# DIEN recommender forward pass: the last recurrent stage takes its gate biases from TensorE instead of from per-partition operands

## The chip, the cores and the metric

The kernel runs on one core of a Trainium2 chip. The metric is the device time of one execution in microseconds (us); the time given for a kernel is the median of its runs. Engines are named as in the profile: PE (TensorE matmul), PEld (TensorE weight load), DVE (VectorE), ACT (ScalarE), POOL (GpSimd), SP (SyncE, which issues DMAs).

## The reference, cut to what matters

A batch of 256 users has histories of up to 200 items. A GRU runs over each history, an attention network scores its outputs against a target item, a softmax turns the scores into weights, and a second GRU whose update gate is scaled by that weight (an AUGRU) runs over the GRU's outputs. Its last state goes with other features through a batch norm and three dense layers. One AUGRU step, with D = 64:

```
i_r, i_z, i_n = split(x @ wih.T + bih);   h_r, h_z, h_n = split(h @ whh.T + bhh)
r = sigmoid(i_r + h_r)
z = a * sigmoid(i_z + h_z)
n = tanh(i_n + r * h_n)
h = (1 - z) * h + z * n          (kept where the history has ended)
```

So each step needs four bias vectors: the sum of both biases for r, the sum for z, that of the input side for n, and that of the state side for n, which is inside the product with r.

## The kernel before, in words

The users are sorted by length into four groups of 64. The features lie on partitions: two recurrences of 64 features fill the 128 partitions, and one or two groups of 64 users fill 64 or 128 columns of `state`. Time runs in bodies of UN = 8 steps. A body has a `Phase`, which says which recurrences it runs in its column blocks: `GG` (GRU on both partition halves), `AG` (AUGRU and GRU), `AA` (AUGRU on both). The phases follow each other in `run`: ALONE (64 columns), SOFT_1, MIX_2, SOFT_2, MIX_3, SOFT_3, MIX_4, SOFT_4 and at last REST, whose two blocks are both AA, so that one instruction covers 128 columns. REST has no attention work and no gathers. Here it has 11 bodies, 88 steps.

Each engine runs its own program over the same steps, and they meet in semaphores. One step u of REST is:

- PE waits for `keep_ok` and adds minus W_r times `keep_t` to `bank_r`, waits for `v_ok` and adds W_r times `v_t` (`r_mm`), waits for `state_ok` and adds the state's share to the right part of `bank_n` (`n_mm`) and to `bank_z` (`z_mm`); all by `add_state` (L644). Then it seeds banks for the next pair of steps with the inputs' share, 256 columns at a time, by `seed` (L638): in even steps `bank_z`; in odd steps, after `r_ok`, `bank_r` and then the left part of `bank_n`. `bank_z` and `bank_n` are doubled, `bank_r` is not.
- ACT computes `r_t` (L944) as soon as `r_mm` is there and `z_t` (L949) after `z_mm`, both as sigmoids with a column of `bias_col` as bias operand, and then `n_t` as a tanh without a bias operand (L957) after `pre_ok`.
- DVE computes in this order, on an in-order queue: `m_t` = (h_n + bias) * r (L1164, after `r_ok` and `n_mm`), `bank_n` += `m_t` + bias (L1170), `az_t` = z * a (L1177, after `z_ok`; the weights a are in `mult`), `keep_t` = (az - 1) * h (L1181), `v_t` = az * n (L1191, after `n_ok`), `state` = v - keep (L1198). L1164 and L1170 take a column of `bias_col` as scalar operand.

A matmul of f32 operands is two instruction pairs on PE (a weight load and a matmul each), so that one call is "x2" in the trace. `start` of a bank's first matmul makes later ones add to it.

Before the loop DVE fills constants (L1040 to L1072) and loads the group lengths (`Plan`). In the first body, PE's `target_queries` (L696 to L704) waits for the target rows and prepares the attention query, ACT copies it (`target_copies`), and DVE's `query_part` adds a bias (L1077).

Of the kernel before, what the change touches and what calls it, by code (L numbers as in the profile page):

```python
# [8 lines left out]
BF16 = mybir.dt.bfloat16  # L9
# [10 lines left out]
P = 128  # L20
# [62 lines left out]
def build_dien(nc, lens_row, lens_col, ints, dense, emb, gate_w, gate_b, att_w1, att_b1, att_w2, att_b2,  # L83
# [3 lines left out]
    with ctx:  # L87
# [50 lines left out]
        minus_r = sb("minus_r", [P, 3, P])  # L138
        gb_col = sb("gb_col", [P, 18])
        bias_col = sb("bias_col", [P, 12])  # L140

        aw1 = sb("aw1", [P, 4, P])
        ab1 = sb("ab1", [P, 1])
# [98 lines left out]
        s_exp = sem("s_exp")  # L242
        s_prob = sem("s_prob")
        s_pt = sem("s_pt")
        s_ptc = sem("s_ptc")
        s_pd = [sem(f"s_pd{g}") for g in range(NG)]
        s_low = sem("s_low")
# [334 lines left out]
        def _(pe):  # L582
# [32 lines left out]
            def use_of(key, body, n0, n1):  # L615
# [10 lines left out]
                    return n0 + 2, ((4, n0 + 2), (5, n0 + 2))  # L626
                return n1 + 1, ((6, n1 + 1), (7, n1 + 1))

            def seed(to, phase, g, x_of):

                for n, (mode, at, width) in enumerate(phase.parts):
                    out_ = to[:, 0:2 * phase.width]
                    if width < phase.width:
                        out_ = out_.rearrange("p (t c) -> p t c", t=2)[:, :, at:at + width]
                    x = x_of(phase.width)
                    if width < phase.width:
                        x = x.rearrange("p (t c) -> p t c", t=2)[:, :, at:at + width]
                    mm(out_, gw[:, 6 * mode + g, :], x, start=n == 0, stop=True, skip_group_check=True)  # L638

            def add_state(to, off, phase, u, w_of, h):  # L640

# [54 lines left out]
            def target_queries():  # L696

                pe.wait_ge(s_target, 64)
                pe.wait_ge(s_feat, 1)
                nc.tensor.transpose(bank_1[:, 0:P], target[:, :, :].rearrange("p c d -> p (c d)"),  # L700
                                    ident[:, :]).then_inc(s_query, 1)
                pe.wait_ge(s_qcopy, 5)
                mm(bank_2[:, 0:4 * S], aw1[:, 0, :], query[:, :, :].rearrange("p k d -> p (k d)"), start=True,
                   stop=True).then_inc(s_hq, 1)  # L704
# [19 lines left out]
            def one(phase, body, nxt=None):  # L724
# [9 lines left out]
                for u in range(UN):  # L734
# [26 lines left out]
                    if u % 2 == 0:  # L761
                        width = phase.att_before if u == 0 else phase.att
                        if u == 2 and phase is ALONE_FIRST:
                            pe.wait_ge(s_hqs, 1)
                        if u == 0 and width:
                            att_layer2(2, width, m - 1)
                        if width:
                            att_layer1(p, width, m)
                        if u == UN - 2:
                            first_filed(phase, body, n0, n1)  # L770
                            if phase is MIX_3:
                                pe.wait_ge(s_filed["x4"], n1 * 2 + 1)
                        seed(bank_z[1 - q], into, Z_, x_of)
                    else:
                        width = phase.att_before if u == 1 else phase.att
                        pe.wait_ge(r_ok, t1)
                        seed(bank_r, into, R_, x_of)
                        seed(bank_n[1 - q], into, N_, x_of)
                        if width and u < UN - 1:
                            if u == 3 and phase.att_before:  # L780
                                pe.wait_ge(s_sc, body + 1)
                            att_layer2(p, width, m)
# [45 lines left out]
        def _(act):  # L828
# [100 lines left out]
            def one(phase, body, nxt=None):  # L929
# [9 lines left out]
                for u in range(UN):  # L939
# [1 line left out]
                    lo = u % 2 * w  # L941
                    act.wait_ge(r_mm, t1)
                    for mode, at, width in phase.parts:
                        last = A(r_t[:, at:at + width], bank_r[:, lo + at:lo + at + width], ACT.Sigmoid,  # L944
                                 bias=bias(mode, R_))
                    last.then_inc(r_ok, 1)
                    act.wait_ge(z_mm, t1)
                    for mode, at, width in phase.parts:
                        last = A(z_t[:, at:at + width], bank_z[q][:, lo + at:lo + at + width], ACT.Sigmoid,  # L949
                                 bias=bias(mode, Z_))  # L950
                    last.then_inc(z_ok, 1)
                    if u % 2:
                        width = phase.att_before if u == 1 else phase.att
# [27 lines left out]
        def _(dve):  # L981
# [92 lines left out]
            plan = Plan(dve)  # L1074
            e = plan.e

            def query_part():  # L1077

                dve.wait_ge(s_hq, 1)
                v.tensor_scalar(hq[:, :, :].rearrange("p k d -> p (k d)"), bank_2[:, 0:4 * S], ab1[:, :], None,  # L1080
                                ALU.add).then_inc(s_hqs, 1)
# [66 lines left out]
            def one(phase, body, nxt=None):  # L1148
# [8 lines left out]
                for u in range(UN):  # L1157
# [2 lines left out]
                    before, after = state[:, (u + UN - 1) % UN, 0:w], state[:, u, 0:w]  # L1160
                    dve.wait_ge(r_ok, t1)
                    dve.wait_ge(n_mm, t1)
                    for mode, at, width in phase.parts:
                        last = v.scalar_tensor_tensor(m_t[:, at:at + width], bank_n[q][:, hn + at:hn + at + width],  # L1164
                                                      bias(mode, HN_), r_t[:, at:at + width], ALU.add, ALU.mult)
                    last.then_inc(mul_ok, 1)
                    dve.wait_ge(mul_ok, t1)
                    for mode, at, width in phase.parts:
                        to = bank_n[q][:, lo + at:lo + at + width]
                        last = v.scalar_tensor_tensor(to, m_t[:, at:at + width], bias(mode, N_), to, ALU.add, ALU.add)  # L1170
# [176 lines left out]
```

## Time and profile before

| | us |
|---|---|
| median of 3 runs | 1081.17 |
| lowest, highest | 1079.91, 1084.33 |
| profiled execution, device time | 1086.5 |
| profiled execution, span from first to last instruction | 1084.8 |
| REST in it, first to last `r_t` (87 step intervals) | 848.80 to 1066.88 |

Busy shares of the span: PE 89%, PEld 76%, DVE 69%, ACT 49%, POOL 51%. The share of busy time is a mean over unlike stages; PE's matmuls overlap each other, so that its busy time is no bound by itself. In the timeline a row gives start, duration, engine, line, operation, the tile written and read, and in square brackets the idle time of that engine before it with what ended it.

### The profile page before, as it was taken

To read this page: it belongs to the slowest core of one execution; us is meant where nothing else is said; L and a number is where in the kernel's file an instruction comes from. 1 tells how busy PE (TensorE), PEld (TensorE's weight loads), DVE (VectorE), ACT (ScalarE), POOL (GpSimd) and SP (SyncE) were. 2 spreads that over 40 slices of the span, in tenths; PEclk is the share of its full clock that TensorE was granted. 3 is DMA by queue.
4 is the path that set the end of the run, shared out by engine and by line. 5 is a ranking of instruction groups with operands and counts; after the bars stand their busy time and mean duration, and the time that the engine had idled before them with its cause. 6 is when DMAs were issued, how large, how long until landed. Compare 5 with 4: busy or idle time off the path is not lost.

```text
span 1084.8 us, 24292 instructions
## 1 busy us (share of the span) xinstructions
PE 968.0 (89%) x6041; PEld 825.7 (76%) x6041; DVE 752.3 (69%) x2915; ACT 536.1 (49%) x1687; POOL 549.8 (51%) x684
## 2 busy tenths in 40 slices
PE   4699999999999999989999998999798877878776
PEld 2698888888888888878888877887687655656554
DVE  7557676676766766768888876887655566666665
ACT  7345555555555555555555544554444334444442
POOL 5777777777767777666777474774610000000000
PEclk9579999999999999999999998999987899999998
DMA  4111111111111111111111111212341110010010
GB/s 128 18 23 27 31 26 26 31 27 26 31 29 27 27 28 29 26 24 35 31 32 30 30 29 35 38 32 41 28 25 25 24 39 19 19 39 19 19 39 0
DMA packets 103326, 32.84 MB, mean 30 GB/s; under 512 B 92979, under 2 KB 102644, under 8 KB 103284
## 3 DMA queue, kind: packets, MB, share of 16 engines
q1 hardware_dynamic: 86004, 23.49, 10.4%
q0 software_dynamic: 17280, 8.88, 6.6%
q8 instruction: 16, 0.26, 0.1%
q14 instruction: 26, 0.21, 0.1%
HBM read 21.10 MB, written 0.73 MB: 20 GB/s over the span
## 4 chain that ended last, share of the span: by engine, by line
PE 62%; DVE 17%; issue 7%; ACT 6%; POOL 3%; DMA 2%; DVEq 1%; POOLq 0%; SPq 0%; ACTq 0%
PE bank_r L644 22%; PE bank_n L644 6%; PE bank_z L644 5%; PE bank L664 5%; PE bank_r L638 5%; DVE m_t L1164 5%; ACT r_t L944 4%; PE bank L657 4%; PE bank L658 4%; PE bank_z L638 4%; DVE keep_t L1181 3%; PE bank_n L638 3%; DVE az_t L1177 3%; DVE bank_n L1170 3%; POOL fetched L491 3%
## 5 line engine op out<-in xcount | busy, mean ns | idle before, releaser
L491 POOL DMA_INDIRECT fetched<-emb,stage_idx x520 | 496.4, 955 | 154.2 <-issue 139.2
L944 ACT ACTIVATE r_t<-bank_r,bias_col 128x64 f32<-128x64 f32 (+1 forms) x432 | 144.7, 339 | 345.6 <-PE bank_r L644 345.4
L1164 DVE SCALAR_TENSOR_TENSOR m_t<-bank_n,bias_col,r_t 128x64 f32<-128x64 f32 (+1 forms) x432 | 134.3, 314 | 222.1 <-ACT r_t L944 185.2
L644 PE MATMUL bank_r<-keep_t,minus_r 128*128 128x64 f32 (+1 forms) x864 | 184.3, 300 | 78.7 <-DVE keep_t L1181 76.6
L644 PEld LDWEIGHTS bank_r<-keep_t,minus_r 128*128 128x128 f32 x864 | 135.2, 197 | 149.8 <-DVE keep_t L1181 141.9
L644 PE MATMUL bank_n<-state,gw 128*128 128x64 f32 (+1 forms) x864 | 187.9, 304 | 0.0
L949 ACT ACTIVATE z_t<-bank_z,bias_col 128x64 f32<-128x64 f32 (+1 forms) x432 | 144.8, 339 | 75.1 <-PE bank_z L644 65.0
L644 PE MATMUL bank_r<-v_t,gw 128*128 128x64 f32 (+1 forms) x864 | 178.5, 293 | 1.4 <-DVE v_t L1194 0.2
L644 PE MATMUL bank_z<-state,gw 128*128 128x64 f32 (+1 forms) x864 | 169.7, 282 | 0.0
L1170 DVE SCALAR_TENSOR_TENSOR bank_n<-m_t,bias_col,bank_n 128x64 f32<-128x64 f32 (+1 forms) x432 | 136.7, 320 | 14.9
L957 ACT ACTIVATE n_t<-bank_n 128x128 f32<-128x128 f32 (+1 forms) x416 | 104.8, 252 | 84.4 <-DVE bank_n L1170 81.0
L644 PEld LDWEIGHTS bank_r<-v_t,gw 128*128 128x128 f32 x864 | 134.8, 198 | 13.4 <-DVE v_t L1191 7.7
L644 PEld LDWEIGHTS bank_z<-state,gw 128*128 128x128 f32 x864 | 135.1, 199 | 0.0
L644 PEld LDWEIGHTS bank_n<-state,gw 128*128 128x128 f32 x864 | 133.6, 197 | 1.7 <-DVE state L1198 0.2
L638 PE MATMUL bank_r<-ring,gw 128*128 (+1 forms) x434 | 128.3, 382 | 1.0 <-ACT ring L863 0.9
L1198 DVE TENSOR_TENSOR state<-v_t,keep_t 128x128 f32<-128x128 f32 (+1 forms) x416 | 108.7, 261 | 14.7 <-DVE v_t L1191 0.4
L638 PE MATMUL bank_n<-ring,gw 128*128 (+1 forms) x434 | 107.6, 334 | 0.0
L638 PE MATMUL bank_z<-ring,gw 128*128 (+1 forms) x434 | 107.3, 333 | 0.0
L664 PE MATMUL bank<-att,aw 128*128 128x128 f32 (+1 forms) x320 | 84.5, 347 | 0.1
L638 PEld LDWEIGHTS bank_r<-ring,gw 128*128 128x128 f32 x434 | 67.0, 196 | 19.8 <-ACT r_t L944 4.1
L657 PE MATMUL bank<-state,aw 128*128 128x128 f32 (+1 forms) x320 | 81.3, 337 | 0.0
L638 PEld LDWEIGHTS bank_n<-ring,gw 128*128 128x128 f32 x434 | 76.1, 199 | 5.6
(156 smaller groups left out, 1085.9 us busy)
## 6 DMA issues: line engine op xcount, KB each, us to landing
ring<-state SPq DMA_DIRECT2D x160, 64.0 KB
mult<-att_dram SPq DMA_DIRECT2D x72, 128.0 KB, 3.1
fetched<-emb,stage_idx POOLq DMA_INDIRECT x520, 2.3
gw<-gate_w SPq DMA_DIRECT2D x1, 768.0 KB, 5.2
aw<-att_w SPq DMA_DIRECT2D x2, 256.0 KB, 3.6
att_dram<-ring SPq DMA_DIRECT2D x4, 128.0 KB
ring<-ints SPq DMA_DIRECT2D x1, 411.0 KB, 3.7
gw<-gate_w SPq DMA_DIRECT2D x2, 192.0 KB, 5.3
```

The source lines that it names most:

```text
L491: return nc.gpsimd.indirect_dma_start(out=dst, out_offset=None, in_=emb[:, :], in_offset=bass.IndirectOffsetOnAxis(ap=idx, axis=0))
L638: mm(out_, gw[:, 6 * mode + g, :], x, start=n == 0, stop=True, skip_group_check=True)
L644: last = mm(to[:, lo:lo + width], w_of(mode), h[:, at:at + width], start=False, stop=True, skip_group_check=True)
L657: mm(bank_1[:, 0:2 * width], aw1[:, 1, :], pair_of_states(p, width), start=True, stop=False)
L658: mm(bank_1[:, 0:2 * width], aw1[:, 3, :], qh[:, p % 2, 0:2 * width], start=False, stop=True).then_inc(s_l1, 1)
L664: mm(bank_2[:, 0:2 * width], aw2[:, p, :], att1[:, 0:2 * width], start=p == 0, stop=p == 3, skip_group_check=True).then_inc(s_l2, 1)
L944: last = A(r_t[:, at:at + width], bank_r[:, lo + at:lo + at + width], ACT.Sigmoid, bias=bias(mode, R_))
L949: last = A(z_t[:, at:at + width], bank_z[q][:, lo + at:lo + at + width], ACT.Sigmoid, bias=bias(mode, Z_))
L957: A(n_t[:, 0:w], bank_n[q][:, lo:lo + w], ACT.Tanh).then_inc(n_ok, 1)
L1164: last = v.scalar_tensor_tensor(m_t[:, at:at + width], bank_n[q][:, hn + at:hn + at + width], bias(mode, HN_), r_t[:, at:at + width], ALU. ...
L1170: last = v.scalar_tensor_tensor(to, m_t[:, at:at + width], bias(mode, N_), to, ALU.add, ALU.add)
L1198: v.tensor_tensor(after, v_t[:, 0:w], keep_t[:, 0:w], ALU.subtract).then_inc(state_ok, 1)
```

## The change

In REST the four AA biases are added by PE. On DVE a setup behind the other constants splits the four bias columns into three bf16 parts each (part, rest, part of the rest ...) into `part_col`; `pick` is a bf16 matrix that is 1 in three rows for each of the four biases and 0 elsewhere. In `target_queries` PE transposes `part_col` (f32) into the free right part of `bank_1`, and `query_part` copies that to `bias_t` (bf16). A matmul of `bias_t` with a slice of `pick` then gives a bias in every column, in f32 in the bank.

In REST, and in the last two steps of SOFT_4 that seed for it, `bank_r` and `bank_z` begin with such a matmul of 256 columns, and their seeds add to it. `bank_n` (both halves, input side and state side) begins with one of 512 columns in the even steps, behind the seed of `bank_z`; its seed in the odd step adds to it. ACT's two sigmoids lose the bias operand, and DVE's two `scalar_tensor_tensor` become `tensor_tensor` (multiply, then add). All other phases keep theirs.

```diff
+            def begin_with_bias(to, g, n):
+                k = {R_: 0, Z_: 1, N_: 2}[g]
+                mm(to[:, 0:n * 2 * P], bias_t[:, :], pick[:, k:k + n, :].rearrange("p k d -> p (k d)"), start=True,
+                   stop=True, skip_group_check=True)
             def seed(to, phase, g, x_of):
+                biased = phase is REST
+                if biased and g != N_:
+                    begin_with_bias(to, g, 1)
...
-                    mm(out_, gw[:, 6 * mode + g, :], x, start=n == 0, stop=True, skip_group_check=True)
+                    mm(out_, gw[:, 6 * mode + g, :], x, start=n == 0 and not biased, stop=True,
+                       skip_group_check=True)
...
                 pe.wait_ge(s_feat, 1)
+                pe.wait_ge(s_parts, 1)
+                nc.tensor.transpose(bank_1[:, P:2 * P], part_col[:, :, :].rearrange("p k d -> p (k d)"),
+                                    ident[:, :]).then_inc(s_partt, 1)
...
                             pe.wait_ge(s_hqs, 1)
+                            pe.wait_ge(s_parts, 2)
...
                         seed(bank_z[1 - q], into, Z_, x_of)
+                        if into is REST:
+                            begin_with_bias(bank_n[1 - q], N_, 2)
...
+                        if phase is REST:
+                            last = A(r_t[:, at:at + width], x, ACT.Sigmoid)
+                        else:
+                            last = A(r_t[:, at:at + width], x, ACT.Sigmoid, bias=bias(mode, R_))
...
+                        if phase is REST:
+                            last = A(z_t[:, at:at + width], x, ACT.Sigmoid)
...
+            v.memset(pick[:, :, :], 0.0)
+            link(v.memset(part_col[:, :, :], 0.0))
+            for k in range(4):
+                last = v.memset(pick[k * E:k * E + 3, k, :], 1.0)
+            left = bias_col[:, 4 * AA:4 * AA + 4]
+            for part in range(3):
+                link(v.tensor_copy(part_b[:, :], left))
+                last = v.tensor_copy(part_col[:, :, part], part_b[:, :])
+                if part < 2:
+                    link(last)
+                    link(v.tensor_tensor(left_b[:, :], left, part_col[:, :, part], ALU.subtract))
+                    left = left_b[:, :]
+            last.then_inc(s_parts, 1)
             def query_part():
+                dve.wait_ge(s_partt, 1)
+                v.tensor_copy(bias_t[:, :], bank_1[:, P:2 * P]).then_inc(s_parts, 1)
...
+                    if phase is REST:
+                        to = bank_n[q][:, lo:lo + w]
+                        v.tensor_tensor(m_t[:, :], bank_n[q][:, hn:hn + w], r_t[:, :], ALU.mult).then_inc(mul_ok, 1)
+                        dve.wait_ge(mul_ok, t1)
+                        last = v.tensor_tensor(to, m_t[:, :], to, ALU.add)
```

## Rows read from the trace of the kernel before

**Rows 1.** Stretches (us; busy us of PE, PEld, DVE, ACT, POOL; granted clock; DMA; GB/s).

```profile
829.00:849.50 20.50, 18.39 (x77) 16.82 (x78) 8.90 (x37) 4.78 (x20) 0.00 (x0) 0.51 0.05 12
848.80:1066.90 218.10, 173.08 (x958) 130.08 (x958) 146.58 (x522) 88.18 (x262) 0.00 (x0) 1.00 0.12 27
```

**Rows 2.** Groups of instructions by line, 848.5 to 1068 us (REST): count, busy us, mean ns.

```profile
L949 ACT ACTIVATE z_t<-bank_z,bias_col 128x128 f32<-128x128 f32 x88 | 32.4, 368 | 14.3 <-PE bank_z L644 14.3
L944 ACT ACTIVATE r_t<-bank_r,bias_col 128x128 f32<-128x128 f32 x88 | 32.4, 368 | 91.1 <-PE bank_r L644 91.1
L1170 DVE SCALAR_TENSOR_TENSOR bank_n<-m_t,bias_col,bank_n 128x128 f32<-128x128 f32 x88 | 31.3, 356 | 3.1
L1164 DVE SCALAR_TENSOR_TENSOR m_t<-bank_n,bias_col,r_t 128x128 f32<-128x128 f32 x88 | 30.8, 350 | 63.9 <-ACT r_t L944 62.2 <-PE bank_n L644 1.7
...
L957 ACT ACTIVATE n_t<-bank_n 128x128 f32<-128x128 f32 x87 | 24.2, 278 | 27.5 <-DVE bank_n L1170 27.4
```

**Rows 3.** Groups by line and shape over the whole span, ACT and DVE.

```profile
L915 ACT ACTIVATE att<-bank 128x128 f32<-128x128 f32 x108 | 29.1, 270 | 0.0
...
L919 ACT ACTIVATE att<-bank,ab 128x128 f32<-128x128 f32 x27 | 9.9, 367 | 10.2 <-PE bank L664 10.2
...
L1103 DVE TENSOR_TENSOR bank<-bank,hq 128x128 f32<-128x128 f32 x108 | 31.5, 291 | 0.4 <-PE bank L658 0.3
...
L1064 DVE MEMSET state<- 128x1024 f32 x1 | 0.9, 912 | 0.2 <-issue 0.2
```

**Rows 4.** Timeline of an odd step of REST and of the even one behind it.

```profile
961.72 0.37 ACT L944 ACTIVATE r_t<-bank_r,bias_col 128x128 f32<-128x128 f32 x1 [1.01 <-PE bank_r L644]
...
962.12 0.35 DVE L1164 SCALAR_TENSOR_TENSOR m_t<-bank_n,bias_col,r_t 128x128 f32<-128x128 f32 x1 [0.68 <-ACT r_t L944]
...
962.13 0.70 PE L638 MATMUL bank_r<-ring,gw 128*128 x2
962.24 0.37 ACT L949 ACTIVATE z_t<-bank_z,bias_col 128x128 f32<-128x128 f32 x1 [0.16 <-PE bank_z L644]
...
962.50 0.36 DVE L1170 SCALAR_TENSOR_TENSOR bank_n<-m_t,bias_col,bank_n 128x128 f32<-128x128 f32 x1
962.67 0.59 PE L638 MATMUL bank_n<-ring,gw 128*128 x2
962.76 0.28 DVE L1177 TENSOR_TENSOR az_t<-z_t,mult 128x128 f32<-128x128 f32 x1
...
963.09 0.29 DVE L1181 SCALAR_TENSOR_TENSOR keep_t<-az_t,state 128x128 f32<-128x128 f32 x1
963.29 0.28 DVE L1191 TENSOR_TENSOR v_t<-az_t,n_t 128x128 f32<-128x128 f32 x1
...
963.43 0.49 PE L644 MATMUL bank_r<-keep_t,minus_r 128*128 128x128 f32 x2 [0.17 <-DVE keep_t L1181]
...
964.51 0.60 PE L638 MATMUL bank_z<-ring,gw 128*128 x2
...
965.90 0.38 PE L644 MATMUL bank_r<-keep_t,minus_r 128*128 128x128 f32 x1 [0.80 <-DVE keep_t L1181]
```

**Rows 5.** Timeline of two steps before REST: `z_t`, then `az_t`.

```profile
834.41 0.52 ACT L949 ACTIVATE z_t<-bank_z,bias_col 128x64 f32<-128x64 f32 x2 [1.19 <-PE bank_z L644]
...
835.08 0.29 DVE L1177 TENSOR_TENSOR az_t<-z_t,mult 128x128 f32<-128x128 f32 x1 [0.45 <-ACT z_t L949]
```

**Rows 6.** Timeline of a body's first step (u = 0) in REST.

```profile
869.59 0.35 DVE L1164 SCALAR_TENSOR_TENSOR m_t<-bank_n,bias_col,r_t 128x128 f32<-128x128 f32 x1 [1.02 <-ACT r_t L944]
```

**Rows 7.** Timeline of SOFT_4: PE behind the seed in its next to last step.

```profile
841.57 1.12 PE L644 MATMUL bank_r<-keep_t,minus_r 128*128 128x64 f32 x4 [0.41 <-DVE keep_t L1181]
```

**Rows 8.** Timeline of the first body, PE.

```profile
35.43 0.48 PE L700 MATMUL bank<-ident,target 128*128 128x128 f32 x1
...
44.64 0.47 PE L611 MATMUL turn_bank<-ident,fetched 128*128 128x128 f32 x1 [3.72 <-DMA fetched<-emb,stage_idx]
...
54.97 0.47 PE L611 MATMUL turn_bank<-ident,fetched 128*128 128x128 f32 x1 [0.69 <-DMA fetched<-emb,stage_idx]
```

More of the change, by code:

```diff
@@ L140, in build_dien @@
         bias_col = sb("bias_col", [P, 12])
+        part_col = sb("part_col", [P, 4, E])
+        part_b = sb("part_b", [P, 4], BF16)
+        left_b = sb("left_b", [P, 4])
+        bias_t = sb("bias_t", [P, P], BF16)
+        pick = sb("pick", [P, 4, 2 * P], BF16)
         aw1 = sb("aw1", [P, 4, P])
@@ L244, in build_dien @@
         s_pt = sem("s_pt")
+        s_parts = sem("s_parts")
+        s_partt = sem("s_partt")
         s_ptc = sem("s_ptc")
@@ L943, in one @@
                     for mode, at, width in phase.parts:
-                        last = A(r_t[:, at:at + width], bank_r[:, lo + at:lo + at + width], ACT.Sigmoid,
-                                 bias=bias(mode, R_))
+                        x = bank_r[:, lo + at:lo + at + width]
+                        if phase is REST:
+                            last = A(r_t[:, at:at + width], x, ACT.Sigmoid)
+                        else:
+                            last = A(r_t[:, at:at + width], x, ACT.Sigmoid, bias=bias(mode, R_))
                     last.then_inc(r_ok, 1)
@@ L948, in one @@
                     for mode, at, width in phase.parts:
-                        last = A(z_t[:, at:at + width], bank_z[q][:, lo + at:lo + at + width], ACT.Sigmoid,
-                                 bias=bias(mode, Z_))
+                        x = bank_z[q][:, lo + at:lo + at + width]
+                        if phase is REST:
+                            last = A(z_t[:, at:at + width], x, ACT.Sigmoid)
+                        else:
+                            last = A(z_t[:, at:at + width], x, ACT.Sigmoid, bias=bias(mode, Z_))
                     last.then_inc(z_ok, 1)
@@ L1162, in one @@
                     dve.wait_ge(n_mm, t1)
[L1163 to L1170, printed above, removed]
+                    if phase is REST:
[3 more added lines that the diff above has]
+                        last = v.tensor_tensor(to, m_t[:, :], to, ALU.add)
+                    else:
+                        for mode, at, width in phase.parts:
+                            last = v.scalar_tensor_tensor(m_t[:, at:at + width],
+                                                          bank_n[q][:, hn + at:hn + at + width], bias(mode, HN_),
+                                                          r_t[:, at:at + width], ALU.add, ALU.mult)
+                        last.then_inc(mul_ok, 1)
+                        dve.wait_ge(mul_ok, t1)
+                        for mode, at, width in phase.parts:
+                            to = bank_n[q][:, lo + at:lo + at + width]
+                            last = v.scalar_tensor_tensor(to, m_t[:, at:at + width], bias(mode, N_), to, ALU.add,
+                                                          ALU.add)
                     last.then_inc(pre_ok, 1)
```

## The prediction

> **What bounds the kernel now.** I first read the table of stretches for the last stage: 218.1 us of the span, clock at 1.00 (its upper level, 2.4 GHz), PE 79% busy, DVE 67%, ACT 40% [rows 1]. No engine is full, so the stage is a loop of waits, and the timeline of one step has to say which. PE idles before the `keep_t` matmul in every step, 0.17 us in the odd one and 0.80 us in the even one, ended by DVE both times; from one such matmul to the next is 965.90 - 963.43 = 2.47 us [rows 4]. Inside the step two arms run from `state` and `v_t` back to `az_t`:
>
> - The r arm: `r_t` 961.72 to 962.09, `m_t` 962.12, `bank_n` 962.50, and then `az_t` at 962.76, which stands behind `bank_n` on DVE's queue and begins 0.10 us before that row ends at 962.86.
> - The z arm: `z_t` waits for PE (0.16 us idle, ended by `bank_z`), runs 962.24 to 962.61, and `az_t` may follow.
>
> From `az_t` on both share `keep_t` (963.09), `v_t` (963.29) and PE. In the trace the r arm looks like the one that ends last, since `r_t` waits 91.1 us for PE and `m_t` 62.2 us for `r_t` [rows 2]. But how early could `az_t` be? In a step before this stage, where it visibly waits for `z_t` (0.45 us idle), it starts at 835.08, and the second of the two `z_t` ends at 834.93: 0.15 us from end to start [rows 5]. In the last stage that distance is 962.76 - 962.61 = 0.15 us as well [rows 4]. So the z arm is level with the r arm: its slack is what the rounding hides, about 0.01 us.
>
> **The change part by part.**
>
> *The four operand columns.* `r_t` and `z_t` take 368 ns, `n_t`, of the same shape and without the column, 278 ns [rows 2]; the attention's two relus of that shape say the same, 367 ns with and 270 ns without [rows 3]. So each sigmoid should lose 0.09 us. No row has a sigmoid without the column; the bounds are 0 and 0.10, and I take 0.09 from the nearest row. The Trainium skill, "ScalarE: Activation LUTs" (What ACT_TABLE_LOAD costs), says that every function runs at the same rate and that one such pointer operand adds about 93 ns. The rows here agree with the second (90 and 97 ns); the first speaks for carrying the tanh's row over to the sigmoid and keeps rival 2 small. By its figure the sum below would be 0.2 us larger. On DVE, `m_t` takes 350 and `bank_n` 356 ns [rows 2]; a `tensor_tensor` with one operand in PSUM takes 291 ns at this width [rows 3]. That is 0.06 and 0.065 us less (bounds: 0 and 0.07).
>
> *What reaches the step.* The r arm becomes shorter by 0.09 + 0.06 + 0.065 = 0.21 us. The z arm loses only the 0.09 of `z_t`: its start is set by PE, whose chain from `state` to `z_mm` is not touched, and ACT is free long before (`r_t` would end at 962.00, `z_t` starts at 962.24). New `az_t`: 962.24 + 0.28 + 0.15 = 962.67, against 962.76 - 0.21 = 962.55 by the r arm. So what is late next is `z_t`, and a step gains 0.09 plus the slack of 0.01, 0.10 us, half of what was taken out. The third way, through `n_t`: `bank_n` ends about 962.65, `n_t` 0.31 us later, and `v_t` could start at 963.00; behind `keep_t` it starts at 963.19. That one has room.
>
> The first step of a body differs: `m_t` has 1.02 us idle before it [rows 6] against 0.68 us in the others [rows 4], and 0.34 us of it is DVE's own loop and register work, not `r_t`. There the shorter sigmoids don't show, and the shorter `m_t` does: 0.06 us (bounds 0 and 0.12).
>
> 11 bodies have 88 steps [rows 2]: 77 x 0.10 + 10 x 0.06 (the very first is below) = 7.7 + 0.6 = 8.3 us.
>
> *The bias matmuls.* PE gets 256 columns in an odd step and 256 + 512 in an even one, 44 times each. No row shows a bf16 matmul. An f32 call of 256 columns is two passes (x2), and the seed of `bank_n` begins 0.54 us after that of `bank_r`, of which about 0.11 is the first pass behind a wait [rows 4]: 0.43 us for the call, 0.21 for a pass. I take one pass, 0.21 us, bounds 0.05 and 0.43. The cover: a seed's record still runs 0.16 us when the next begins (962.83 against 962.67), so the 0.17 us idle of an odd step are 0.33 us of room; `r_ok` and `keep_ok` both come about 0.1 us earlier, which leaves it there. 0.21 fits. In the even step 0.80 + 0.16 - 0.10 = 0.86 us of room stand against 3 x 0.21 = 0.63, and that is why it matters that the bias of `bank_n` is in the even step: in the odd one it would need 0.63 of 0.33. Cost 0; without the cover every us of it would be on the path. By the Trainium skill, "TensorE: Matmul & The Clock Gate" (Back-to-back issue gap), 256 columns would be some 0.11 us, an estimate, and the sum would be the same.
>
> *The way in.* The last two steps of SOFT_4 seed with bias too, at a clock of 0.51 (near the lower level, 1.2 GHz) [rows 1], where a pass of 256 columns costs about 0.43. PE's idle time before `keep_t` there is 0.41 us [rows 7]; 3 x 0.43 = 1.3 less that is 0.9 at worst, and 0 at a quarter of the price. The last step has no idle time to speak of and adds 0.1 to 0.4. I take 0.5 us for both, bounds 0.1 and 1.3.
>
> *The setup.* A memset of 128x1024 takes 0.91 us [rows 3], and `pick` has 1024 columns; with the other memset, four of 256 columns (a quarter each) and eight small instructions in a chain, each below the 0.29 us of a 128-column operation [rows 3] (2.3 us at most, 1.5 taken), it makes 0.9 + 0.2 + 0.9 + 1.5 = 3.5 us on DVE, before the first `m_t`. PE waits for it (`s_parts`) in front of the target transposes, which stood at 35.43 [rows 8], and what is queued behind is everything of PE's second step; I expect them some 3.2 us later. All of it lands in PE's wait for the gathers, 3.72 us before 44.64, and what is left over in the next one, 0.69 us before 54.97 [rows 8]. POOL's gathers wait for none of it. Cost 0, bounds 0 and 1.5; if the cover were gone it is 3.2 us. The copy into `bias_t` stands in the same shadow.
>
> The sum: 8.3 - 0.5 = 7.8 us less. The profiled execution has 1086.5 us and would have 1078.7. It lies 5.3 us above the median of the runs, 1081.17, and the stage is the same in both as far as a profile can say, so I take the sum off the median: 1073.4 us.
>
> **The rivals.**
>
> 1. *All of the r arm reaches the end.* If `az_t` were not held by `z_t`, the step would lose up to 0.21 us: 77 x 0.21 + 10 x 0.12 - 0.5 = 16.9, 1064.3 us. For it: the chain of waits runs through `r_t`. Against it: the 0.15 us of [rows 5].
> 2. *A shorter cover for `az_t`.* Should the sigmoid keep its 368 ns, the step gains 0.01: 0.8 + 0.6 - 0.5, 1080.3 us. The same order of time follows if DVE's `tensor_tensor` lets the next instruction start only at its end: `az_t` begins 0.10 us before the end of `bank_n` now [rows 4], and without that overlap would be at 962.65 + 0.04 or later, a gain of 0.07 at most: 1075.7 us. The Trainium skill, "VectorE: DVE Perf Modes" (The DRAIN you can't avoid), has such a flush behind every operation, though it lets an operation that is not held start earlier; the row contradicts the flush for the operation with a scalar column.
> 3. *PE becomes the bound, slower.* If a bias matmul costs as much as an f32 one, 0.43 us per 256 columns, the odd step is 0.43 - 0.33 = 0.10 late and the even one 1.29 - 0.86 = 0.43, less the gain of 0.10 each: 0.33 x 44 = +14.5 us, with 2 on the way in 1097 us. It decides from about 0.35 us per 256 columns, where (3 x 0.35 - 0.86) + (0.35 - 0.33) eats the 0.20 us of a pair. For it: nothing but that no row has the type, or a change of type between weights. Against: one pass instead of two.
> 4. *The setup shows.* With the gains as forecast and 3.2 us not hidden, 1076.6 us.
>
> **How the numbers follow.** Forecast 0.66, with its own range of 1069 to 1077; rival 1 0.10, rival 2 0.12, rival 3 0.06, rival 4 0.06. About 0.5% (5.4 us) is what a measurement can tell from no change, so faster ends at 1075.8. Faster: 0.9 of the forecast, rival 1, a third of rivals 2 and 4, 0.75. Slower: rival 3 and a little for the start, 0.06. Same: 0.19. The range 1065 to 1080 takes in nearly all of rivals 1, 2 and 4.
>
> **What would show it.** In the changed profile: sigmoids of REST at 278 ns and its two `tensor_tensor` near 291; steps of 2.37 us instead of 2.47 (2.26 speaks for rival 1); `az_t` with a short idle time ended by `z_t`, 0.15 us behind its end; PE still idle before `keep_t` in both steps (none there speaks for rival 3); the first turns still at 44.6 and 55.0. The prediction is wrong if the step changes by other than 0.07 to 0.13 us, or if the difference arises outside the last stage.

## The result, and the profile after

The changed kernel takes 1071.12 us in the median of 6 runs (1068.93 to 1073.75), the kernel before 1080.91 us in the 6 runs beside them: a ratio of 0.9905, with a 95% interval of 0.9879 to 0.9931. That is 9.8 us less, by the interval 7.5 to 13.1; forecast were 7.8 us. Timed again later, the ratio was 0.9913 (0.9880 to 0.9946).

The profiled execution has 1069.65 us of device time and a span of 1067.9, against 1086.5 and 1084.8 before. These 16.9 us must not all be read as the change's. From the first to the last `r_t` of REST it is 841.56 to 1051.16, 209.61 us instead of 218.08: 8.47 us. The other 8.4 us lie outside REST, where the profiled spans of all kernels below differ by up to 12 us in no order of the changes (column "rest" in the table of the experiments).

The table of stretches of the changed kernel, for the way in and for REST; the columns are those of [rows 1].

```profile
821.50:842.20 20.70, 18.55 (x79) 17.06 (x81) 8.85 (x37) 4.85 (x21) 0.00 (x0) 0.51 0.05 12
841.50:1051.20 209.70, 179.74 (x1068) 139.53 (x1089) 140.14 (x522) 72.53 (x262) 0.00 (x0) 1.00 0.12 28
```

ACT lost 15.7 us of work in REST and DVE 6.4, PE gained 6.7 by the records that it has (all of it at the upper level), and the stage became 8.4 us shorter. The clock is the same in both stretches as in [rows 1], so the difference is not one of clock.

The groups by line of the changed kernel in 841 to 1052.5 us: count, busy us, mean ns, then the idle time before them.

```profile
L661 PE MATMUL bank_r<-keep_t,minus_r 128*128 128x128 f32 x175 | 42.9, 327 | 29.9 <-DVE keep_t L1235 23.9
...
L1213 DVE TENSOR_TENSOR bank_n<-m_t,bank_n 128x128 f32<-128x128 f32 x88 | 26.0, 295 | 3.0
...
L1211 DVE TENSOR_TENSOR m_t<-bank_n,r_t 128x128 f32<-128x128 f32 x88 | 25.7, 292 | 61.8 <-ACT r_t L969 59.3 <-PE bank_n L661 2.5
...
L969 ACT ACTIVATE r_t<-bank_r 128x128 f32<-128x128 f32 x88 | 24.5, 278 | 94.9 <-PE bank_r L661 94.9
L977 ACT ACTIVATE z_t<-bank_z 128x128 f32<-128x128 f32 x88 | 24.4, 278 | 22.6 <-PE bank_z L661 22.6
...
L639 PE MATMUL bank_r<-pick,bias_t 128*128 128x256 bf16 x44 | 12.4, 283 | 0.0
L639 PE MATMUL bank_z<-pick,bias_t 128*128 128x256 bf16 x44 | 12.1, 274 | 0.0
L639 PE MATMUL bank_n<-pick,bias_t 128*128 128x512 bf16 x22 | 8.3, 379 | 0.0
```

Against [rows 2], the sigmoids went from 368 to 278 ns, `m_t` from 350 to 292, `bank_n` from 356 to 295. PE still idles before the `keep_t` matmuls, 0.14 us in an odd step and 0.37 us in an even one, so it did not become the bound. (The 29.9 us of the row are too many: of the 44 bias matmuls on `bank_n` 22 have no record in the trace, and their time counts there as idle.)

The timeline of an odd step and the even one behind it in the changed kernel, to be read beside [rows 4]:

```profile
945.28 0.47 PE L661 MATMUL bank_n<-state,gw 128*128 128x128 f32 x2
...
945.48 0.28 ACT L969 ACTIVATE r_t<-bank_r 128x128 f32<-128x128 f32 x1 [1.06 <-PE bank_r L661]
...
945.81 0.28 PE L639 MATMUL bank_r<-pick,bias_t 128*128 128x256 bf16 x1
...
945.85 0.29 DVE L1211 TENSOR_TENSOR m_t<-bank_n,r_t 128x128 f32<-128x128 f32 x1 [0.65 <-ACT r_t L969]
945.93 0.60 PE L654 MATMUL bank_r<-ring,gw 128*128 x2
946.01 0.28 ACT L977 ACTIVATE z_t<-bank_z 128x128 f32<-128x128 f32 x1 [0.25 <-PE bank_z L661]
...
946.18 0.29 DVE L1213 TENSOR_TENSOR bank_n<-m_t,bank_n 128x128 f32<-128x128 f32 x1
946.37 0.59 PE L654 MATMUL bank_n<-ring,gw 128*128 x2
946.43 0.29 DVE L1231 TENSOR_TENSOR az_t<-z_t,mult 128x128 f32<-128x128 f32 x1
...
947.10 0.49 PE L661 MATMUL bank_r<-keep_t,minus_r 128*128 128x128 f32 x2
...
948.18 0.27 PE L639 MATMUL bank_z<-pick,bias_t 128*128 128x256 bf16 x1
...
948.72 0.38 PE L639 MATMUL bank_n<-pick,bias_t 128*128 128x512 bf16 x1
...
949.47 0.49 PE L661 MATMUL bank_r<-keep_t,minus_r 128*128 128x128 f32 x2 [0.37 <-DVE keep_t L1235]
```

From one `keep_t` matmul to the next it is 949.47 - 947.10 = 2.37 us. `z_t` ends at 946.29 and `az_t` starts 0.14 us later. `m_t` no longer starts right behind `r_t`: `r_t` ends at 945.76 and `m_t` starts 0.10 us later, where it had been 0.03 us in [rows 4], although the view still names `r_t` as the one that ended the idle time. In the trace, DVE's wait for `n_mm` (the state's share of `bank_n` on PE, L661) ends at 945.81, behind `r_t`'s end. This is a third arm that the prediction did not have.

### The profile page after: what moved, and what is told of

Read it like the earlier page. It is cut to its first block, busy times and chain, and to the rows that moved or that the text cites. A ratio compares the mean times of both kernels' runs of the same rounds, so it can differ in the third digit from the quotient of the medians.

```text
span 1067.9 us, 24557 instructions
## 1 busy us (share of the span) xinstructions
PE 963.4 (90%) x6154; PEld 823.8 (77%) x6177; DVE 748.5 (70%) x2930; ACT 520.8 (49%) x1687; POOL 549.7 (51%) x684
## 4 chain that ended last, share of the span: by engine, by line
PE 64%; DVE 17%; issue 7%; ACT 3%; POOL 3%; DMA 2%; DVEq 1%; POOLq 0%; SPq 0%; ACTq 0%
PE bank_r L661 22%; PE bank_n L661 9%; PE bank_z L661 5%; PE bank L681 5%; PE bank_r L654 5%; PE bank L674 4%; PE bank L675 4%; PE bank_z L654 3%; DVE keep_t L1235 3%; DVE az_t L1231 3%; PE bank_n L654 3%; POOL fetched L498 3%; DVE m_t L1211 2%; DVE m_t L1216 2%; ACT r_t L971 2%
## 5 line engine op out<-in xcount | busy, mean ns | idle before, releaser
L661 PE MATMUL bank_r<-keep_t,minus_r 128*128 128x64 f32 (+1 forms) x864 | 181.9, 296 | 64.2 <-DVE keep_t L1235 56.0
L661 PEld LDWEIGHTS bank_r<-keep_t,minus_r 128*128 128x128 f32 x864 | 132.6, 194 | 134.3 <-DVE keep_t L1235 125.3
L971 ACT ACTIVATE r_t<-bank_r,bias_col 128x64 f32<-128x64 f32 (+1 forms) x344 | 112.4, 331 | 244.5 <-PE bank_r L661 241.7
L1216 DVE SCALAR_TENSOR_TENSOR m_t<-bank_n,bias_col,r_t 128x64 f32<-128x64 f32 (+1 forms) x344 | 103.6, 305 | 146.8 <-ACT r_t L971 126.3
L661 PE MATMUL bank_n<-state,gw 128*128 128x64 f32 (+1 forms) x864 | 186.5, 301 | 0.2
L661 PE MATMUL bank_r<-v_t,gw 128*128 128x64 f32 (+1 forms) x864 | 175.9, 289 | 1.6 <-DVE v_t L1248 0.2
L661 PE MATMUL bank_z<-state,gw 128*128 128x64 f32 (+1 forms) x864 | 168.1, 280 | 0.0
L661 PEld LDWEIGHTS bank_r<-v_t,gw 128*128 128x128 f32 x864 | 132.1, 195 | 14.2 <-DVE v_t L1245 8.5
L979 ACT ACTIVATE z_t<-bank_z,bias_col 128x64 f32<-128x64 f32 (+1 forms) x344 | 112.3, 331 | 58.4 <-PE bank_z L661 47.8
L661 PEld LDWEIGHTS bank_z<-state,gw 128*128 128x128 f32 x864 | 133.4, 197 | 0.0
L661 PEld LDWEIGHTS bank_n<-state,gw 128*128 128x128 f32 x864 | 131.2, 193 | 2.3 <-DVE state L1252 0.5
L654 PE MATMUL bank_r<-ring,gw 128*128 (+1 forms) x434 | 123.3, 370 | 1.0 <-ACT ring L886 0.9
L1223 DVE SCALAR_TENSOR_TENSOR bank_n<-m_t,bias_col,bank_n 128x64 f32<-128x64 f32 (+1 forms) x344 | 105.4, 311 | 11.7
```

Of the source, the lines that this page charges most:

```text
L654: mm(out_, gw[:, 6 * mode + g, :], x, start=n == 0 and not biased, stop=True, skip_group_check=True)
L661: last = mm(to[:, lo:lo + width], w_of(mode), h[:, at:at + width], start=False, stop=True, skip_group_check=True)
L971: last = A(r_t[:, at:at + width], x, ACT.Sigmoid, bias=bias(mode, R_))
L979: last = A(z_t[:, at:at + width], x, ACT.Sigmoid, bias=bias(mode, Z_))
```

## The experiments

In all of them a step is the median distance of two `r_t` (first steps of a body, about 0.3 us longer, apart), REST is the time from its first to its last `r_t`, and "rest" is the span of the profiled run less REST. Differences of REST up to 0.4 us say nothing of the change: its very first step takes 2.69 us in "after", where the granted clock rises from 0.50 to 1.00 at 842.3 us, 0.7 us behind the first `r_t`, and 2.28 us in "after, again", where it has already risen.

| kernel | bias by PE | step, us | REST, us | rest, us | ratio to before (95%) |
|---|---|---|---|---|---|
| before | none | 2.467 | 218.08 | 866.7 | 1 |
| after | r, z, n | 2.367 | 209.61 | 858.3 | 0.9905 (0.9879 to 0.9931) |
| setup only | none | 2.467 | 218.28 | 858.7 | 1.0016 (0.9979 to 1.0052) |
| z only | z | 2.467 | 218.00 | 858.0 | 0.9995 (0.9971 to 1.0019) |
| r and n | r, n | 2.459 | 216.19 | 855.7 | 0.9989 (0.9963 to 1.0015) |
| r and z | r, z | 2.44 | 215.82 | 862.3 | 0.9984 (0.9964 to 1.0005) |
| z and n | z, n | 2.367 | 209.60 | 859.9 | single run |
| n in odd steps | r, z, n | 2.367 | 209.13 | 865.6 | single run |
| the same, twice | r, z, n | 2.394 and 2.340 in turn, 2.367 in the mean | 209.40 | 859.2 | single run |
| before, early address | none | 2.467 | 218.09 | 860.1 | single run |
| fixed weights | r, z, n | 2.321 | 205.36 | 858.3 | 0.9888 (0.9854 to 0.9922) |
| after, again | r, z, n | 2.367 | 209.15 | 854.5 | 0.9913 (0.9880 to 0.9946) |
| fixed weights, r operand | z, n | 2.34 to 2.35 | 207.18 | 855.6 | single run |

### One part at a time

Four kernels take the changed one and keep the operand columns of some gates:

```diff
+BY_PE = ()
-                biased = phase is REST
+                biased = phase is REST and g in BY_PE
...
-                        if into is REST:
+                        if into is REST and N_ in BY_PE:
...
-                        if phase is REST:
+                        if phase is REST and R_ in BY_PE:
```

and so on for `z_t` and for DVE's pair. The other three have `(Z_,)`, `(R_, N_)` and `(R_, Z_)` there. Setup alone:

> The setup, the transposes and the copy into bias_t stay, but REST takes all four biases as operands again, as the kernel before does. Theory (the gain is made in the steps of REST alone): step 2.47 us, REST 218 us from its first to its last r_t, and the whole within 2 us of the kernel before, about 1081. Rival (the setup itself helps: PE waits for it in the first body, its work closes up against the gathers, and the clock rises near 50 us instead of 68): REST 218 us as well, but the body that began at 83.7 us begins near 79.3, and the whole is some 4 us shorter, 1077.

Measured: 1079.74 us against 1077.97 (ratio 1.0016, 0.9979 to 1.0052), steps of 2.467. So the setup brings no gain that shows. That its 3.8 us cost nothing the times can't prove, since the interval goes from 2.3 us less to 5.6 us more; the trace says so ("The setup" below). The question behind the rival here was the start of the profiled changed kernel, where the clock rose earlier than before. These are stretches of 56 to 66 us, the granted clock third from the end: of the kernel before,

```profile
56.00:66.00 10.00, 10.00 (x48) 10.00 (x49) 5.18 (x20) 4.24 (x18) 7.84 (x11) 0.50 0.11 19
```

of the changed one,

```profile
56.00:66.00 10.00, 9.79 (x71) 8.68 (x70) 7.18 (x30) 5.81 (x23) 7.85 (x10) 1.00 0.15 27
```

and of the setup alone:

```profile
56.00:66.00 10.00, 10.00 (x50) 9.81 (x50) 5.97 (x24) 4.33 (x18) 7.84 (x11) 0.56 0.15 27
```

The changed kernel ran this stretch at the upper level, the other two at or near the lower one, with the same setup in two of the three. With z and n by PE, which has that setup too, it is 0.50. The early rise is worth 4.4 us where it lasts: the first `r_t` of the third body starts at 78.33 instead of 82.72 us. The second profile of the changed kernel has it as well (78.27); all the other kernels here have not (81.65 to 83.21), though most of them start with the same instructions. What decides it is open; it is not the setup by itself.

The bias of z alone:

> Only the bias of z comes from PE; r_t, m_t and bank_n keep their operand columns. Theory (two arms, level in the kernel before: the r arm through r_t, m_t, bank_n and the z arm through z_t): the r arm is untouched and holds the step at 2.466 us, z_t 278 ns, REST 218 us, no gain from it. Rival (the z arm alone was the bound): step 2.37 us, REST 209.6 us, the whole 8 us shorter than the kernel with the setup alone.

Measured: 2.467 us per step, REST 218.00, ratio 0.9995. `z_t` at 277 ns is worth nothing while `r_t` still has its column.

The biases of r and n alone:

> The biases of r and of the candidate come from PE (r_t 278 ns, m_t and bank_n 291 to 295 ns); z_t keeps its operand column and 368 ns. Theory (two level arms): the z arm holds the step, which loses only its slack of 0.01 to 0.02 us: 2.45 us, REST 216.5 to 217.5 us, the whole 1 us less than with the setup alone. Rival (the r arm, on which the chain of waits runs, is the bound): 2.26 us a step, REST near 200 us, 16 us less.

Measured: 2.459 us per step, REST 216.19, ratio 0.9989. All that the r arm lost bought 0.008 us per step, the slack that the prediction put at 0.01; then `z_t` with its column decides, as the distance from its end to `az_t` shows, 0.14 us:

```profile
950.28 0.37 ACT L980 ACTIVATE z_t<-bank_z,bias_col 128x128 f32<-128x128 f32 x1 [0.25 <-PE bank_z L662]
...
950.79 0.29 DVE L1232 TENSOR_TENSOR az_t<-z_t,mult 128x128 f32<-128x128 f32 x1
```

The steps of both came as expected (REST of "r and n" is 0.3 us below its range), and they show that the two arms were level.

The biases of r and z alone:

> The biases of r and z come from PE, so that both sigmoids take 278 ns; m_t and bank_n stay scalar_tensor_tensor with their columns (350 and 356 ns), and PE has no 512-column matmul. Theory (two level arms): both become shorter by 0.09 us, so the step is 2.375 us, within 0.01 of the whole change: the candidate's half of it buys next to nothing. REST 210 to 210.5 us. Rival (each removed column counts): the step is 2.42 us, half way, REST 214 us.

Measured: 2.44 us per step, REST 215.82, ratio 0.9984. Neither number that was expected: the theory's 2.375 is missed by far, and the rival's 2.42 too. The 0.09 us that `r_t` lost are worth 0.03 in the step. The timeline of this kernel says where the rest went:

```profile
950.92 0.47 PE L662 MATMUL bank_n<-state,gw 128*128 128x128 f32 x2
951.12 0.28 ACT L970 ACTIVATE r_t<-bank_r 128x128 f32<-128x128 f32 x1 [1.01 <-PE bank_r L662]
...
951.49 0.35 DVE L1217 SCALAR_TENSOR_TENSOR m_t<-bank_n,bias_col,r_t 128x128 f32<-128x128 f32 x1 [0.65 <-ACT r_t L970]
...
951.65 0.28 ACT L978 ACTIVATE z_t<-bank_z 128x128 f32<-128x128 f32 x1 [0.25 <-PE bank_z L662]
951.88 0.36 DVE L1224 SCALAR_TENSOR_TENSOR bank_n<-m_t,bias_col,bank_n 128x128 f32<-128x128 f32 x1
```

`r_t` ends at 951.395 and the second pass on `bank_n` at 951.386, by the trace's finer times. `m_t` starts 0.107 us behind the latter. With the column `r_t` ended at 962.08 and `m_t` followed 0.034 us later [rows 4]. The ends of PE's rows are modelled, but DVE's own waits say the same: the one for `n_mm` ends at 951.449 here, behind `r_t`, and at 962.042 in the kernel before, ahead of `r_t`'s end at 962.082. So `m_t` has two inputs that come nearly together, and a shorter `r_t` only hands the wait over to PE's `bank_n`.

From this came a theory of three arms, and a forecast that follows from it: r by PE should be worth nothing in the whole change. The kernel has `BY_PE = (Z_, N_)`:

> The biases of z and of the candidate come from PE; r_t keeps its operand column (368 ns) and PE has no bias matmul in the odd steps. Theory (three arms end at az_t: z through z_t; r through r_t and the two DVE operations; and n, from the matmul of bank_n through the same two, which lets m_t start only 0.10 us behind a short r_t): m_t starts 0.03 us behind r_t's end, the r arm is 2.34 to 2.35 us, the z arm 2.37 us holds the step, which is that of the whole change, 2.367 us, REST 209 to 210 us. Rival (two arms, r_t's column worth its 0.09 us): the same start of m_t, but a step of 2.37 to 2.40 us; a step of 2.44 or more would throw out both.

Measured: steps of 2.367 us and REST of 209.60, the changed kernel's to 0.01 us. Of the four operand columns that the change takes away, that of r does nothing there.

### Where the bias of the candidate stands

The change puts it into the even steps. Here it goes ahead of its own seed in the odd one:

```diff
                         seed(bank_z[1 - q], into, Z_, x_of)
-                        if into is REST:
-                            begin_with_bias(bank_n[1 - q], N_, 2)
...
                         seed(bank_r, into, R_, x_of)
+                        if into is REST:
+                            for _ in range(1):
+                                begin_with_bias(bank_n[1 - q], N_, 2)
                         seed(bank_n[1 - q], into, N_, x_of)
```

> The 512-column bias matmul of bank_n stands in the odd steps, in front of the seed of bank_n, instead of in the even ones. Theory (a bf16 matmul costs 0.11 us per 256 columns; PE has about 0.30 us of room ahead of the keep_t matmul in an odd step): 0.22 us fit, steps stay 2.367 us, odd and even alike, PE's idle time before keep_t in odd steps falls to near 0. Rival (the price of the prediction, 0.21 us per 256 columns, 0.43 for this one): odd steps are 0.13 us or more longer, 2.50, REST 215 us.

Measured: 2.367 us per step and REST of 209.13. The odd step carries 768 columns of bias and loses nothing. Next, the same matmul twice, `range(2)` (the second begins the bank anew):

> As the one before, but the 512-column matmul is issued twice in a row (the second overwrites the first with the same values). Theory (room 0.30 us, 0.215 us each): 0.43 us overrun the room by about 0.13, odd steps near 2.50 us, even steps 2.367, REST 215 us. Rival (the matmuls or the change of weights cost more than 0.22 us each): odd steps 2.6 us or more; (less): no change.

Measured: REST of 209.40, a pair of steps 4.734 us as before. That is a miss of the theory; "no change" was a rival. The timeline shows why, an odd step of this kernel (of the two bias matmuls the first has no record here):

```profile
946.10 0.38 PE L639 MATMUL bank_n<-pick,bias_t 128*128 128x512 bf16 x1
...
946.32 0.59 PE L654 MATMUL bank_n<-ring,gw 128*128 x2
...
946.75 0.38 PE L661 MATMUL bank_r<-keep_t,minus_r 128*128 128x128 f32 x2
946.80 0.29 DVE L1253 TENSOR_TENSOR state<-v_t,keep_t 128x128 f32<-128x128 f32 x1
...
947.19 0.44 PE L661 MATMUL bank_n<-state,gw 128*128 128x128 f32 x2
...
947.39 0.28 ACT L970 ACTIVATE r_t<-bank_r 128x128 f32<-128x128 f32 x1 [1.09 <-PE bank_r L661]
947.47 0.39 PE L661 MATMUL bank_z<-state,gw 128*128 128x128 f32 x2
```

512 columns take 0.22 us of PE (946.10 to 946.32), half of what the prediction set. The `keep_t` matmul has no idle time before it any more and stands 0.13 us late against `state`, and the next `r_t` 0.03 us: the distances of `r_t` alternate between 2.394 and 2.340 us. But PE's matmul on `bank_z`, on which `z_t` hangs, starts 0.67 us behind `state`, no later than the 0.68 us of the changed kernel (947.28 to 947.96), because it could not start before `state` anyway. PE's idle time before `keep_t` was therefore not the whole room: behind it, up to the matmuls on `state`, comes a second one. The two matmuls are not free on the way in: the last step of SOFT_4, at a clock of 0.51, takes 6.19 us from `r_t` to `r_t` here and 5.33 us in the changed kernel.

### What holds the z arm

Between the end of `z_t` and the start of `az_t` stand 0.14 us in every kernel where the z arm decides (median 0.141 in "r and n" and in the changed one). In the trace DVE does a register operation there, 0.057 us, that computes the address of the weights for this step and waits for `z_t`; `az_t` starts 0.104 us behind its start. First I tried to have the address early, in the kernel before:

```diff
+                    weights_at = None
+                    if phase.aug:
+                        weights_at = dve.snap(limited(flip + u * P, 0, (2 * UN - 1) * P))
                     dve.wait_ge(r_ok, t1)
...
-                        v.tensor_tensor(share, z_t[:, :], multf[:, bass.ds(limited(flip + u * P, 0, (2 * UN - 1) * P), P)],
+                        v.tensor_tensor(share, z_t[:, :], multf[:, bass.ds(weights_at, P)],
```

> The kernel before, with one thing moved: DVE computes the address of the attention weights ahead of its wait for r_ok, not between its wait for z_ok and az_t. Theory (level arms before the change): the z arm becomes about 0.1 us shorter, the r arm holds, steps stay 2.466 us and REST 218 us; az_t starts 0.09 us ahead of bank_n's end as before. Rival (the address computation itself is on the path): steps about 2.37 us, REST 209 us.

Measured: 2.467 us per step, but the register operation still stood behind the wait for `z_t` (0.057 us, `az_t` 0.118 behind its start). The edit did not do what it says, so this run tells nothing about the address.

The next one takes the address away altogether. ACT has time behind `n_t` and copies the next step's weights to a small tile at a fixed place:

```diff
+        a_t = sb("a_t", [P, 2, P])
...
                     A(n_t[:, 0:w], bank_n[q][:, lo:lo + w], ACT.Tanh).then_inc(n_ok, 1)
+                    if phase is REST and u < UN - 1:
+                        weights = mult[:, :, :].rearrange("p k d -> p (k d)")
+                        at = limited(flip + (u + 1) * P, 0, (2 * UN - 1) * P)
+                        A(a_t[:, (u + 1) % 2, :], weights[:, bass.ds(at, P)], ACT.Copy)
...
+                        weights = multf[:, bass.ds(limited(flip + u * P, 0, (2 * UN - 1) * P), P)]
+                        if phase is REST and u:
+                            weights = a_t[:, u % 2, :]
+                        v.tensor_tensor(share, z_t[:, :], weights, ALU.mult).then_inc(az_ok, 1)
```

> The changed kernel, but ACT copies the next step's slice of the attention weights into a small tile of fixed address (steps u = 1 to 7 of REST), so that DVE needs no register work for the address of its operand between the wait for z_t and az_t. Theory (in the changed kernel z_t, then an address computation on DVE's queue of 0.06 us, then az_t ends last, and it is 0.10 us that the address costs; behind it waits the n arm: bank_n's share of the state on PE, m_t, bank_n, az_t): the z arm alone would give steps of 2.367 - 0.10 = 2.27 us, the n arm holds at 2.438 (both sigmoids by PE, n by DVE) - 0.06 - 0.06 = 2.32 us. So steps of 2.32, REST from first to last r_t 205.5 to 206.5 us instead of 209.6, 3 to 4 us less in all. az_t begins about 0.04 us behind the end of z_t or right behind bank_n. Rival A (the address is not what holds az_t behind z_t, 0.14 us are the wait itself): steps of 2.367 as in the changed kernel, REST 209.6. Rival B (the copy on ACT, about 0.25 us and its own address work, stands in the way of the next r_t): steps over 2.37, slower.

Measured: 2.321 us per step, REST 205.36, 3.8 us less than the changed kernel run beside it (209.15). The timeline of one step:

```profile
946.48 0.47 PE L662 MATMUL bank_n<-state,gw 128*128 128x128 f32 x2
...
946.68 0.28 ACT L971 ACTIVATE r_t<-bank_r 128x128 f32<-128x128 f32 x1 [0.81 <-PE bank_r L662]
...
947.06 0.29 DVE L1217 TENSOR_TENSOR m_t<-bank_n,r_t 128x128 f32<-128x128 f32 x1 [0.65 <-ACT r_t L971]
...
947.21 0.28 ACT L979 ACTIVATE z_t<-bank_z 128x128 f32<-128x128 f32 x1 [0.25 <-PE bank_z L662]
...
947.39 0.29 DVE L1219 TENSOR_TENSOR bank_n<-m_t,bank_n 128x128 f32<-128x128 f32 x1
...
947.59 0.28 DVE L1240 TENSOR_TENSOR az_t<-z_t,a_t 128x128 f32<-128x128 f32 x1
...
947.89 0.30 ACT L992 ACTIVATE a_t<-mult 128x128 f32 x1
```

The register operation is gone from DVE's queue in these steps. `az_t` now starts 0.205 us behind the start of `bank_n`, where it was 0.247 in the changed kernel; the step lost 0.046. So the z arm did hold it, and now `m_t`, `bank_n` and `az_t` stand as close as DVE takes them, from PE's `bank_n` on: the n arm, at the length that the theory gave. How much of the 0.10 us the address was worth by itself is not shown, since the n arm stops the gain at 0.046. In the times, 1064.41 us (1063.20 to 1068.47) stands against 1067.09 (1064.95 to 1070.94) of the changed kernel on the same chip: the medians differ by 2.7 us the same way, but the 6 runs of each overlap, and both intervals to the kernel before do. It is the best of the versions here by its trace; the times alone would not prove it. For the one beside it:

> The changed kernel once more, for a comparison on the same chip with the version with weights of fixed address: REST 209.6 us from first to last r_t, steps of 2.367 us; about 0.991 of the kernel before by every theory.

Measured: 209.15 us and 2.367, ratio 0.9913, as expected.

The last one has the fixed weights and r's bias as operand:

> As the version with weights of fixed address, but the bias of r stays a column operand of ACT's sigmoid (z and n by PE). Theory of three arms: the r arm, 2.467 us in the kernel before, loses only the two DVE operations' 0.06 us each, 2.345 us; with the z arm at 2.27 it is the r arm that decides: steps of 2.34 to 2.35, REST 207.5 to 208.5 us, 2 us more than with r by PE. So the part of the change that was worth nothing in the changed kernel (r by PE) is worth 0.03 us per step once the z arm is shorter. Rival (the address is not what holds az_t): steps of 2.367, the same in both versions.

Measured: steps of 2.342 to 2.346 us and REST of 207.18, 1.8 us more than with r by PE. The same part of the change that was worth 0.00 us in the changed kernel is worth 0.021 to 0.025 us per step here.

The arms, each as long as a step takes where that arm decides:

| arm | as in the kernel before | as in the changed kernel |
|---|---|---|
| r: `r_t`, `m_t`, `bank_n`, `az_t` | 2.467 (before; z only) | 2.346 with r's column kept; without it, at most 2.321 |
| z: `z_t`, address, `az_t` | 2.459 (r and n) | 2.367 (after; z and n) |
| n: PE's `bank_n`, `m_t`, `bank_n`, `az_t` | 2.44 (r and z) | 2.321 (fixed weights) |

## Why the prediction was right, and where it was not

**The bound.** Right: a loop of waits with two arms level to 0.01 us, of which the z arm decides next. The chain of waits alone pointed at the r arm; the distance of `z_t` to `az_t` in steps that visibly wait for it [rows 5] decided it, and "z only" and "r and n" bear it out from either side.

**The step.** Forecast -0.10 us, measured 2.467 - 2.367 = 0.100. The terms were 0.09 for the sigmoid (368 to 278 ns: 0.090) and 0.01 of slack (0.008).

**The r arm's 0.21 us.** Wrong, though nothing hung on it in the end. It added 0.09, 0.06 and 0.065, but `m_t` waits for PE's `bank_n` too, which lets it start only 0.03 us sooner than `r_t`'s old end did; 0.03 + 0.058 + 0.061, about 0.15 us, is all there was. Rival 1, at 1064.3 us, could therefore not have come true: with no z arm at all the n arm holds the step at 2.321. That the forecast held all the same is luck in part. The prediction saw 0.12 us between the two arms (962.55 against 962.67); in truth the n arm, which it had left out, was only 0.046 us shorter than the z arm (2.321 against 2.367), and a longer one would have eaten into the 0.10.

**Rival 2.** The sigmoid did lose its 0.09 us. Its second mechanism, no overlap between `tensor_tensor` instructions, is contradicted too: in the kernel with fixed weights `az_t` starts 0.09 us before `bank_n` ends (947.591 against 947.681). The Trainium skill, "VectorE: DVE Perf Modes" (The DRAIN you can't avoid), has the flush, and the exception for an operation that is not held; this trace shows the exception.

**First steps of a body.** Forecast 0.06 us less, measured 0.114 (30.62 us to 29.37 us in 11 of them), the upper bound that was given. The row that answers to [rows 6], with what follows it:

```profile
861.81 0.29 DVE L1211 TENSOR_TENSOR m_t<-bank_n,r_t 128x128 f32<-128x128 f32 x1 [1.02 <-ACT r_t L969]
...
862.13 0.29 DVE L1213 TENSOR_TENSOR bank_n<-m_t,bank_n 128x128 f32<-128x128 f32 x1
862.34 0.28 DVE L1231 TENSOR_TENSOR az_t<-z_t,mult 128x128 f32<-128x128 f32 x1
```

The idle time of 1.02 us is the old one, so `m_t` hangs on DVE's own loop work, as said. But then `z_t` has long been there, and `bank_n`'s 0.06 us counts as well as `m_t`'s. The working had left it out.

**The sum in REST.** 8.47 us instead of 8.3: the 11 first steps 1.25 instead of 0.6, the other 76 intervals 7.22 instead of about 7.7. Two small things took the latter down: the second step of a body is 2.375, and one single step, the fifth of REST, takes 2.61, with 0.28 us of idle time of DVE before `state`. Every kernel with the setup has such a step there (2.41 us with the fixed weights, 2.59 to 2.70 in the others), the kernel before and "early address" have none. Its cause is open.

**The bias matmuls.** Cost 0 was right, the price of a pass was not. 256 columns were set at 0.21 us; the start of one to the start of the next matmul is 0.12 us (945.81 to 945.93). The Trainium skill's estimate in the prediction, 0.11 from "TensorE: Matmul & The Clock Gate" (Back-to-back issue gap), was the better one. The step that failed by it is "in the odd one it would need 0.63 of 0.33": there it needs 0.12 + 0.22 = 0.34, and the runs that put it there, once and twice, keep the step. So the placement in the even steps is worth nothing in REST, and the rule that idle time before the `keep_t` matmul is PE's whole room was wrong with it.

**The way in.** 0.5 us was forecast. The last two steps of SOFT_4 take 5.047 and 5.333 us from `r_t` to `r_t` (831.177, 836.224, 841.557), against 5.046 and 5.227 (838.529, 843.575, 848.802): 0.11 us more, at the same clock of 0.51. The rows that answer to [rows 7]:

```profile
832.64 0.42 PE L639 MATMUL bank_z<-pick,bias_t 128*128 128x256 bf16 x1
832.85 1.06 PE L654 MATMUL bank_z<-ring,gw 128*128 x2
834.22 1.12 PE L661 MATMUL bank_r<-keep_t,minus_r 128*128 128x64 f32 x4 [0.30 <-DVE keep_t L1235]
...
837.69 0.42 PE L639 MATMUL bank_r<-pick,bias_t 128*128 128x256 bf16 x1
837.90 1.06 PE L654 MATMUL bank_r<-ring,gw 128*128 x2
```

At that level too a pass is half of what was set, 0.21 us instead of 0.43, and the idle time before `keep_t` only shrinks from 0.41 to 0.30 us.

**The setup.** Right in size and cover. DVE's setup runs from 34.69 to 38.46 us, 3.8 instead of 3.5. These are PE's rows that answer to [rows 8]:

```profile
38.60 0.45 PE L718 MATMUL bank<-ident,part_col 128*128 128x128 f32 x1 [3.22 <-DVE part_col L1114]
38.84 0.42 PE L720 MATMUL bank<-ident,target 128*128 128x128 f32 x1
...
44.78 0.48 PE L618 MATMUL turn_bank<-ident,fetched 128*128 128x128 f32 x1 [0.51 <-DMA fetched<-emb,stage_idx]
```

The new transpose starts 3.2 us after the place that the old ones had, and the wait for the gather shrinks from 3.72 us to 0.51: it swallowed 3.2 us, and the first turn is 0.14 us late.

**The whole, and where it arose.** REST gives 8.47 us, the way in and the setup take 0.11 and 0.14: 8.2 us against 7.8 forecast and 9.8 between the medians (7.5 to 13.1 by the interval). The prediction called itself wrong if the difference arose outside the last stage. In the profiled pair half of it did, 8.4 of 16.9 us. For that the kernel before is no fixed mark: its "rest" is 866.7 us in this profile, and 860.1 us in "early address", which starts with the same work. The two profiles of the changed kernel have 858.3 and 854.5, and the early rise of the clock saves 4.4 in each. Whether that rise belongs to the change, and has a share in the medians, is not shown.

## What to carry to other kernels

Before a shorter operation is booked as a gain, list everything that each waiting instruction joins, and give each arm around the loop its own length. Here three arms lay within 0.03 us of each other, so that z alone, r with n, and r with z brought 0 to 0.03 us per step and the whole 0.10; and r, worth nothing in the whole, counted again once the z arm was shorter. And idle time in front of one instruction is not the room of a queue: what counts is by when the instruction on the deciding arm must start, further down.

## What the runs showed of the hardware

- An address computed from a register, behind a wait on DVE, stands in the path: 0.14 us from the end of `z_t` to `az_t`, in which the register operation takes 0.057 us and `az_t` starts 0.104 behind its start. Without it the step lost 0.046 us, until another arm held.
- A `[128, 1]` column as scalar operand costs a 128-column operation on DVE 58 to 61 ns (350 to 292, 356 to 295), one as bias on ACT 90 ns (368 to 278). That it is the column and not the second operation is borne out by `keep_t`, a `scalar_tensor_tensor` with constants alone and operands of that size: 293 ns in the kernel before, 292 in the changed one.
- A bf16 matmul of 256 columns takes PE 0.11 to 0.12 us, from its start to the next one's, at a granted clock of 1.00 (948.18 to 948.29 and 945.81 to 945.93) and 0.21 us at 0.51; one of 512 columns 0.22 us at 1.00.
- A copy of 128x128 f32 within SBUF takes ACT 302 ns, longer than a sigmoid of that size from PSUM (278 ns).
